# Macaron block on one core's 512 tokens: tables built on the chip, loads in twelve pieces on two queues, v in its final layout, q/k splits on GpSimd, the last feed-forward in three chunks

### What does this kernel compute?

```python
# per sequence: x is (512, 128)
x = x + 0.5 * ffn(layernorm(x))          # front
x = x + attn(layernorm(x))
x = x + 0.5 * ffn(layernorm(x))          # back

def ffn(x):      # weights are int32, scaled by 1/127; hidden width 384
    return (silu(x @ wg.T) * (x @ wu.T)) @ wd.T

def attn(x):     # 16 query heads, 4 key/value heads of 8; causal
    q, k, v = x @ Wq + bq, x @ Wk + bk, x @ Wv + bv
    out = softmax(mask(q @ k.T / sqrt(8))) @ v
    out = layernorm(out) * ln_g + ln_b
    return out @ Wo + bo
```

### What was edited?

- The constants are no longer loaded. The identity, its fp16 copy, the two masks and the spread table are built by GpSimd and VectorE; the padded k and v weights, the bias rows and the head patterns are filled from small arrays. The input arrays are now `x`, `wg`, `wu`, `wd`, `wq`, `small`, `bias`, `wkv` and `wo`; nine loads go over SyncE's queue and three over ScalarE's (x1, x2, x3).
- Warm-up matmuls have 256 columns instead of 512, and there are 19 instead of 11. The order of every engine's steps is new.
- k and v are separate steps. v is computed with the tokens as the stationary operand, in eight matmuls of 64 columns that write 32 rows each, directly in the layout of `mix`; VectorE's transpose is gone.
- For tiles 2 and 3, the split of q and k in high and low halves is on GpSimd, from fp32 copies that ScalarE writes.
- The last tile's back feed-forward is in three chunks of 128 columns, each with gate and up in one bank, then Silu on ScalarE instead of tanh, one VectorE multiply instead of two passes, and its third of the down projection; a third table load on ScalarE stands ahead of it.

```diff
+++ PE_ORDER
+    warm.0/7 warm.1/7 warm.2/7 warm.3/7 warm.4/7 warm.5/7 warm.6/7 warm.7/7 warm.8/7 warm.9/7 warm.10/7 warm.11/7 warm.12/7
+    warm.13/7 warm.14/7 turn.ln1.0/1 warm.15/7 warm.16/7 turn.ln1.1/0 gate.front.0/2 up.front.0/5 warm.17/7 gate.front.1/4
+    up.front.1/0 turn.ln1.2/6 down.front.0.0/5 turn.ln1.3/4 down.front.1.0/2 gate.front.2/6 up.front.2/5 gate.front.3/0
+    up.front.3/3 bias.0/4 down.front.2.0/1 turn.ln2.0/2 down.front.3.0/5 turn.ln2.1/6 k.0/1 q.0/3 k.1/4 q.1/6 v.0/2 q_spread.0/3
+    q_spread.1/0 wo_mean.0/1 turn.ln2.2/5 scores.0.2/4 scores.0.0/2 scores.0.3/3 scores.1.2/0 scores.0.1/6 turn.ln2.3/1 q.2/2
+    k.2/5 k.3/1 q.3/6 scores.1.5/2 mturn.0/4 scores.1.6/1 scores.1.3/3 scores.1.1/5 q_spread.2/0 scores.1.4/2 scores.1.7/6
...
+    gate_up.back.3.0/0 gate_up.back.3.1/4 gate_up.back.3.2/5 down.back.2.0/1 down.back.3.0/0 down.back.3.1 down.back.3.2
...
+++ SCALAR_ORDER
+    gate_weights.0 high.ln1.0 up_weights.0 high.ln1.1 silu.front.0 down_weights.0 silu.front.1 high.ln1.2 high.ln1.3 q_weights.0
+    silu.front.2 silu.front.3 bo_all.0 turned.ln2.0 turned.ln2.1 k_high.0 q_high.0 k_high.1 q_high.1 v_copy.0 spread_copy.0
+    spread_copy.1 turned.ln2.2 turned.ln2.3 q_high.2 k_high.2 k_high.3 m_rows.0 q_high.3 exp_table.0 spread_copy.2 v_copy.1
+    v_copy.2 v_copy.3 exp.0.2 m_rows.1 spread_copy.3 exp.1.3 exp.1.6 exp.1.0 exp.0.1 exp.1.1 exp.1.5 exp.1.4 exp.1.2 o_copy.1
...
+    turned.inner.3 tanh.back.0 tanh.back.2 silu_table.0 high.ln3.3 silu.back.3.0 silu.back.3.2 silu.back.3.1
...
+++ POOL_ORDER
+    masks.2 masks.0 var_eps.ln1.0 power.ln1.0 var_eps.ln1.1 power.ln1.1 var_eps.ln1.2 power.ln1.2 var_eps.ln1.3 ident16.0
+    power.ln1.3 pair.0 spread.0 v_weights.0 k_weights.0 masks.1 spread.1 var_eps.ln2.0 power.ln2.0 var_eps.ln2.1 power.ln2.1
+    carry.0 carry.1 var_eps.ln2.2 power.ln2.2 var_eps.ln2.3 k_diag.0 power.ln2.3 k_diag.1 q_split.2 q_rest.2 k_split.2 k_split.3
+    k_rest.2 q_split.3 k_rest.3 carry.3 carry.2 q_rest.3 k_diag.2 k_diag.3 var_eps.inner.1 power.inner.1 var_eps.inner.0
...
-            load(0)
-            load(1)
-            sp.dma_start(wgu_i[:, :], wgu).then_inc(gu_loaded, 16)
-            sp.dma_start(wd_i[:, :], wd).then_inc(down_loaded, 16)
-            load(2)
-            sp.dma_start(params16[:, :], packed16).then_inc(consts_loaded, 16)
-            load(3)
+            sp.dma_start(x_rows[:, 0, :], x[0:P, :]).then_inc(landed["x0"], 16)
+            sp.dma_start(wg_i[:, :], wg).then_inc(landed["wg"], 16)
+            sp.dma_start(wu_i[:, :], wu).then_inc(landed["wu"], 16)
+            sp.dma_start(wd_i[:, :], wd).then_inc(landed["wd"], 16)
+            sp.dma_start(wq_f[:, :], wq).then_inc(landed["wq"], 16)
+            sp.dma_start(small_s[:, :], small).then_inc(landed["small"], 16)
+            sp.dma_start(wkv_f[:, :, :], wkv).then_inc(landed["wkv"], 16)
+            sp.dma_start(bias_f[0:BIAS_ROWS, :], bias).then_inc(landed["bias"], 16)
+            sp.dma_start(wo_f[:, :], wo).then_inc(landed["wo"], 16)
...
+            def gate_up(f, i, c):
+                pe.wait_ge(*after("low", ffn_ln[f], i))
+                if f == "front":
+                    pe.wait_ge(*after("gate_weights", 0))
+                    pe.wait_ge(*after("up_weights", 0))
+                ps = begin("gate_up", f, i, c, known=[("low", ffn_ln[f], i)])
+                hidden(ps[:, 0:P], wg_s, f, i, [c])
+                return hidden(ps[:, P:2 * P], wu_s, f, i, [c])
...
-                for k in range(*FFN_PARTS[f, i][c]):
+                for k in [c] if (f, i) in SPLIT else range(CHUNKS):
...
-            def kv(i):
+            def k(i):
                 pe.wait_ge(*after("turned", "ln2", i))
-                pe.wait_ge(*after("bkv_low", 0))
-                pe.wait_ge(consts_loaded, 16)
-                ps, a = begin("kv", i, known=[("turned", "ln2", i)]), PACK["wkv"][0]
-                part(ps[:, 0:3 * P], bias_rows[:, :], par16("groups"), start=True)
-                for n in range(3):
-                    last = part(ps[:, P * n:P * n + P], params[:, a + P * n:a + P * n + P], turned["ln2"][:, i, :])
+                pe.wait_ge(*after("k_weights", 0))
+                pe.wait_ge(*after("bias_low", 0))
+                pe.wait_ge(rows_zeroed, 1)
+                ps = begin("k", i, known=[("turned", "ln2", i)])[:, 0:P]
+                part(ps, bias16[:, 0:P], ones16[:, :], start=True)
+                return part(ps, wk_s[:, :], turned["ln2"][:, i, :])
+            def v(i):
+                pe.wait_ge(*after("turned", "ln2", i))
+                pe.wait_ge(*after("v_weights", 0))
+                pe.wait_ge(*after("bias_low", 0))
+                pe.wait_ge(*after("pair", 0))
+                ps = begin("v", i, known=[("turned", "ln2", i)])[:, 0:P]
+                part(ps, pair_rows[:, :], bias16[:, P:2 * P], start=True)
+                for u in range(2):
+                    for s in range(2):
+                        for b in range(IN_PAIR):
+                            r, tokens = KB * (IN_PAIR * s + b), WIDE * u + KB * s
+                            last = part(ps[r:r + KB, WIDE * u:WIDE * u + WIDE], turned["ln2"][:, i, tokens:tokens + KB], wv_s[:, b, :, :])
                 return last
...
+            act.dma_start(x_rows[:, 1, :], x[P:2 * P, :]).then_inc(landed["x1"], 16)
+            act.dma_start(x_rows[:, 2, :], x[2 * P:3 * P, :]).then_inc(landed["x2"], 16)
+            act.dma_start(x_rows[:, 3, :], x[3 * P:4 * P, :]).then_inc(landed["x3"], 16)
...
+            def silu(f, i, c=None):
+                if c is None:
+                    act.wait_ge(*after("gate", f, i))
+                    return activate(ffn[f]["h"][:, i, :], bank("gate", f, i)[:, 0:HIDDEN], ACT.Silu, scale=SILU_SCALE)
+                act.wait_ge(*after("gate_up", f, i, c))
+                return activate(ffn[f]["h"][:, i, P * c:P * c + P], bank("gate_up", f, i, c)[:, 0:P], ACT.Silu, scale=SILU_SCALE)
...
-                act.wait_ge(*after("k_low", i))
-                for half in range(2):
-                    r = slice(WIDE * half, WIDE * half + WIDE)
-                    last = copy(v_turned[r, i, :, :, :],
-                                bank("kv", i)[r, P:3 * P].rearrange("p (a u s c) -> p a u s c", a=PAIRS, s=2, c=KB)[:, :, :, half, :])
-                return last
+                act.wait_ge(*after("v", i))
+                return copy(v_diag[:, 2 * i:2 * i + 2, :, :].rearrange("p u a e -> p (u a e)"), bank("v", i)[:, 0:P])
...
+            v.memset(ones[:, :], 1.0).then_inc(ones_set, 1)
+            v.memset(bias16[:, :], 0.0)
+            v.memset(wk_s[:, :], 0.0)
+            v.memset(wv_s[:, :, :, :], 0.0)
+            v.memset(ones16[:, :], 1.0).then_inc(rows_zeroed, 1)
...
-            def v_diag_(i):
-                dve.wait_ge(*after("v_copy", i))
-                return v.transpose(v_diag[:, :, 2 * i:2 * i + 2, :], v_turned[:, i, :, :, :])
...
+                if (f, i) in SPLIT:
+                    dve.wait_ge(*after(silu_of(f, i), f, i, c))
+                    part, ups = slice(P * c, P * c + P), bank("gate_up", f, i, c)[:, P:2 * P]
+                else:
+                    dve.wait_ge(*after(silu_of(f, i), f, i))
+                    dve.wait_ge(*after("up", f, i))
+                    part, ups = slice(0, HIDDEN), bank("up", f, i)[:, 0:HIDDEN]
+                return v.tensor_tensor(F["hu"][:, i, part], F["h"][:, i, part], ups, ALU.mult)
...
+            pool.wait_ge(ones_set, 1)
+            g_.affine_select(ident[:, :], ones[:, :], [[-1, P]], ALU.is_equal, 0.0, 0, 1).then_inc(ident_built, 1)
...
+            def ident16_(_):
+                pool.wait_ge(ident_built, 1)
+                return g_.tensor_copy(ident16[:, :], ident[:, :])
+            def masks_(n):
+                if n == 0:
+                    pool.wait_ge(zeroed, 1)
+                    return g_.affine_select(mask_s[:, :].rearrange("p (g k) -> p g k", k=KB), warm[:, 0:P].rearrange("p (g k) -> p g k", k=KB),
+                                            [[0, G], [1, KB]], ALU.is_ge, MASKED, 0, -1)
+                if n == 1:
+                    pool.wait_ge(zeroed, 1)
+                    return g_.affine_select(mask_t[:, :].rearrange("p (s b k) -> p s b k", s=2, k=KB),
+                                            warm[:, 0:P].rearrange("p (s b k) -> p s b k", s=2, k=KB),
+                                            [[-KB, 2], [0, IN_PAIR], [-1, KB]], ALU.is_ge, MASKED, 0, 1)
+                pool.wait_ge(ident_built, 1)
+                return g_.tensor_copy(eye[:, :], ident[:, 0:WIDE])
+            def pair(_):
+                pool.wait_ge(*load_of("small"))
+                shape = [P, 2, IN_PAIR, KB]
+                return g_.tensor_copy(pair_rows[:, :].rearrange("p (s b k) -> p s b k", s=2, k=KB),
+                                      par("pair").unsqueeze(1).unsqueeze(3).to_broadcast(shape))
+            def k_weights(_):
+                pool.wait_ge(*load_of("wkv"))
```

(62 more changed lines are left out.)

322 lines of the change are left out of this document (173 added, 149 removed).

### Where does the old version spend its time?

How to read it: one execution, slowest core, us unless ns; L and a number is a source line. 1 busy time by engine, 2 the same in 40 slices (tenths; PEclk the granted TensorE clock), 3 DMA queues, 4 the chain that set the end, 5 groups by cost and what they waited for, 6 DMA issues and landing times.

```text
span 68.6 us, 1988 instructions; the slowest of 8 cores (65.8 to 68.6 us)
## 1 busy us (share of the span) xinstructions
PE 61.5 (90%) x707; PEld 42.4 (62%) x707; DVE 49.4 (72%) x146; ACT 39.9 (58%) x94; POOL 20.9 (30%) x53
## 2 busy tenths in 40 slices
PE   3971999999999999999999999999999999777960
PEld 1301279999997555674456385665764986466940
DVE  1207472599969999999999999996091535898950
ACT  5100472676496958337799662989999935451200
POOL 6046900026598960006000000002509510440000
DMA  0889940000000000000000000000000000000112
GB/s 0 126 173 279 283 173 0 0 0 0 14 0 0 0 5 0 14 0 0 0 0 0 10 0 0 0 0 10 0 0 0 10 0 0 0 10 0 38 38 77
DMA packets 1593, 2.16 MB, mean 31 GB/s; under 512 B 176, under 2 KB 1072, under 8 KB 1584
## 3 DMA queue, kind: packets, MB, share of 16 engines
q1 hardware_dynamic: 1584, 2.03, 11.4%
HBM read 1.77 MB, written 0.26 MB: 30 GB/s over the span
## 4 chain that ended last, share of the span: by engine, by line
PE 74%; DVE 10%; DMA 6%; POOL 3%; issue 2%; ACT 1%; SPq 1%; DVEq 0%
PE banks L297 69%; DMA params<-packed 6%; PE banks L323 3%; DVE m_part L620 3%; DVE ln_bn L565 1%; PE banks L434 1%; DVE ln_low L579 1%; POOL ln_rstd L666 1%; POOL inner_rstd L666 1%; DVE back_hu L591 1%; ACT ln_high L470 1%; POOL ln_var L662 1%; SPq L272 1%; ACT mixed L518 1%; DVE x_att L644 1%
## 5 line engine op out<-in xcount | busy, mean ns | idle before, releaser
L514 ACT ACTIVATE probs<-banks 128x512 f32<-128x512 f32 x36 | 19.4, 648 | 4.2 <-PE banks L297 4.0
L620 DVE TENSOR_REDUCE m_part<-banks 128x4 f16<-128x512 f32 (+3 forms) x36 | 20.1, 617 | 0.3
L297 PE MATMUL banks<-k_diag,q_rows 128*128 128x512 f16 (+3 forms) x40 | 12.2, 348 | 0.0
L297 PE MATMUL banks<-q_rows,k_diag 128*128 128x512 f16 (+1 forms) x40 | 11.9, 359 | 0.1
L297 PE MATMUL banks<-probs,v_diag 128*32 128x128 f32 (+1 forms) x320 | 9.7, 265 | 0.0
L297 PEld LDWEIGHTS banks<-probs,v_diag 128*32 128x32 f32 x320 | 7.9, 110 | 1.4 <-ACT probs L514 0.7
L297 PE MATMUL banks<-ln_high,wgu_s 128*128 128x128 f16 x48 | 7.7, 253 | 0.5 <-DVE ln_low L579 0.3
L297 PE MATMUL banks<-ln_low,wgu_s 128*128 128x128 f16 x48 | 7.6, 251 | 0.0
L297 PE MATMUL banks<-masks_b 128*128 128x128 bf16 (+1 forms) x32 | 7.5, 246 | 0.0
L685 POOL TENSOR_TENSOR k_diag<-k_rows,params 128x256 f16<-128x256 f16 x8 | 5.1, 667 | 6.5 <-DVE k_rows L610 6.5
L666 POOL TENSOR_TENSOR ln_rstd<-ln_var,neg_half 128x1 f32<-128x1 f32 x12 | 6.7, 563 | 0.6
(11 more groups left out here) (81 smaller groups left out, 101.4 us busy)
## 6 DMA issues: line engine op xcount, KB each, us to landing
wgu_i<-wgu SPq DMA_DIRECT2D x1, 384.0 KB, 6.0
params<-packed SPq DMA_DIRECT2D x1, 352.5 KB, 7.0
params<-packed SPq DMA_DIRECT2D x1, 320.5 KB, 6.7
params<-packed SPq DMA_DIRECT2D x1, 256.0 KB, 4.3
out<-y SPq DMA_DIRECT2D x4, 64.0 KB, 1.6
wd_i<-wd SPq DMA_DIRECT2D x1, 192.0 KB, 6.0
params<-packed SPq DMA_DIRECT2D x1, 160.0 KB, 6.6
params<-packed SPq DMA_DIRECT2D x1, 64.0 KB, 2.1
```

The costliest lines, as they stand in the source:

```text
L297: return mm(ps, w, x, start=start, stop=True, skip_group_check=True)
L514: return activate(probs[i][:, e, :], bank("logits", i, e), ACT.Exp)
L620: return v.tensor_reduce(o, bank("scores", i, c)[:, 0:ROWS * (z - a)].rearrange("p (a u b k) -> p a b u k", a=PAIRS, b=IN_PAIR, k=KB), AX. ...
```

### How fast was the old version?

| | |
|---|---|
| median of 3 runs | 70.68 us |
| the profiled execution's own time | 70.43 us |
| its span, slowest core (0) | 68.6 us |
| spans of the eight cores | 65.8 to 68.6 us |
| busy: TensorE, VectorE, ScalarE, GpSimd | 61.5, 49.4, 39.9, 20.9 us |
| first gate matmul starts | 9.26 us |
| HBM read | 1.77 MB |

### What was expected?

TensorE was taken to bound the kernel from first gate matmul to last mix, VectorE nearly as full. Start 2.2, middle 0.8 and end 1.3 sum to 4.3 us, so 70.7 becomes 66.4 us, range 64.7 to 68.5.

### What happened to the run time?

New time over old: 0.974, so faster.

The changed kernel takes 68.75 us (median of 4 runs, 68.28 to 68.95) against 70.69 us of the kernel before on the same chip: ratio 0.974, 95% interval 0.969 to 0.978, 1.9 us faster. The forecast was 66.4 us with a range of 64.7 to 68.5: the direction was right, the size was a little under half of what was forecast, and the time lies above the range.

A forecast was written before the change was run, and what follows sets the result against it.

The forecast's parts named there:

- The first gate matmul near 6 us: Start: identity built on chip, x0 alone in front, gate weights apart; transpose near 4.9, gate matmul from 9.26, 3.2 us earlier.
- One microsecond of that lost again in stalls: Behind the earlier start: 1 us of 3.2 lost, as tiles come one after another and GpSimd has more between norms.
- the 2.2 that the start was to bring net: Start: 3.2 us from the earlier first gate matmul, less 1 us expected lost in stalls, net 2.2 us.
- 0.8 us of TensorE's time from k and v: Middle: v in narrow matmuls writing different rows side by side, 0.2 us less for each tile, 0.8 us in all.
- VectorE's relief: Middle: VectorE loses four transposes and four q and k passes, which keeps it from becoming the limit; no size given.
- 1.3 us from the last tile in chunks: End: three chunks with one multiply each mostly overlap; tanh to residual 1.4 us instead of 2.7, 1.3 us less.
- The estimate of 1.4 us from the activation to the residual: Last tile: in three chunks with one multiply each, most of the 2.7 us overlaps, leaving 1.4 us.
- The table load free or some tenths: ScalarE: the 1.28 us table load falls into idle time before the last tile's transpose, or costs some tenths.
- The way to a slower kernel, GpSimd too late for the scores of tiles 2 and 3: GpSimd's serial chain late, TensorE idles some 3 us, table load delays 1.3 us: about 71 us; slower over 1%: 0.04.

### Why was the prediction right in direction and wrong in size?

The main cause of the gain is that TensorE starts its unbroken run of work earlier. Its first gate matmul starts at 7.68 us instead of 8.90 (medians of the cores). With one wait added that puts it back to 8.96 us, and all the rest of the change kept, the kernel took 70.23 us against 68.75: 1.48 of the 1.94 us are gone. That is rather the upper end, as this run's stretch from the first gate to the first scores also grew, from 11.46 to 12.20 us. The rest of the gain is 0.5 us in the last tile, and what the attention gained (1.7 us on equal steps) less what the front feed-forward lost again (1.0 us). That the changed kernel is faster, that TensorE bounds it and that an earlier start is carried to the end was forecast and held. The sum was 4.3 us and 1.94 came; these are its terms.

- **The first gate matmul near 6 us: wrong, it was 7.7, and this is the step that cost most.** The estimate had tile 0's transpose wait for the identity and come 1.6 us earlier without it. In the kernel before the load with the identity was there at 5.44 us, and the transpose at 6.52 waited for VectorE's norm, which stood behind the statistics of tiles 1 and 2. With the identity built on the chip the transpose starts at 6.26 us, before at 6.29 (medians). The 1.22 us come from behind it: the gate weights, loaded apart from the up weights, land at 5.4 us instead of 7.1, and their cast ends at 5.9 instead of 8.65. No run puts the gate weights alone back. The estimate took tile 0's chain by itself. The forecast did say that GpSimd would be busier; it did not follow VectorE's fixed order. In the changed kernel tile 0's norm stands behind the statistics of tile 2 and tile 0's low half behind those of tile 3. These loads were issued by 1.72 us and landed at 5.65 and 7.18, beside 384 KB of weights; tile 0's rstd (the reciprocal of the deviation, which its norm needs) was ready at 4.53 and the norm ran at 5.86. With VectorE's order changed so that tiles 0 and 1 go first the first gate matmul came at 6.61 us and the time at 68.21 us. With these two loads put ahead of the weights it was 67.28 us (two runs), 1.5 us better than the changed kernel.
- **One microsecond of that lost again in stalls: it was lost, but not in stalls.** From the first gate to the first scores it is 11.46 us in the changed kernel and 11.55 before, but with 1.0 us less of the steps for q, k and v (the spread of q over its blocks included) in it, which the new order puts behind the first scores. TensorE idles only 0.15 us there. The microsecond is work: the bias step now has two fp32 matmuls and takes 0.78 us (13.97 to 14.75) where it took 0.29, a warm-up matmul takes 0.21, and two more transposes fall into the stretch (0.65 us for five, 0.42 for three). So the size of this term came out by luck. With 1.22 us at the first gate instead of 3.2, some 0.3 us are left of the 2.2 that the start was to bring net at the first scores on equal steps.
- **0.8 us of TensorE's time from k and v: wrong, nothing was saved.** A k and a v step take 0.34 + 0.52 = 0.86 us; the kv step, its bias matmul included, took 0.83. The forecast read 0.83 us for the three fp32 matmuls alone; that figure runs to their modelled end, and the next matmul starts 0.67 us after they do. The eight narrow fp32 matmuls do run side by side: all of them hold TensorE for 0.36 us, where one fp32 matmul of 128 columns holds it for 0.28. But 0.28 + 0.36 us are hardly less than 0.67, and the two bias matmuls take 0.06 + 0.16 where the one took 0.16.
- **The attention's gain was not in the sum.** From the first scores to the last mix each core needs 34.7 us instead of 35.4, although 1.0 us more of q, k and v steps stand in it; without these steps it is 31.1 instead of 32.7. VectorE was as full as TensorE there (12.90 of 13.00 us busy) and is now at 11.80 in the same window (10.6 to 12.0 over the cores). The forecast counted VectorE's relief as nothing by itself. With the q and k splits of tiles 2 and 3 back on VectorE the stretch was 36.2 us and the time 69.90. In that run TensorE waits 1.1 us for these passes, which depends on where in VectorE's order they stand, so it bounds the effect from above. The new order of every engine's steps is the rival cause of this gain; it was not tried apart from the relief, and how the gain divides stays open.
- **1.3 us from the last tile in chunks: the mechanism was right, the size was not; 0.5 us.** From the last tile's first gate matmul to its residual it is 2.76 us, and 3.24 with the old form put back, which took 69.63 us in all. The estimate of 1.4 us from the activation to the residual took the chunks as flowing without a gap. They did not: ScalarE took them as 0, 2, 1, VectorE as 0, 1, 2, with another tile's residual in between. With one order on both engines it was 1.93 us on the slowest core, where the changed kernel has 2.32, and the way from the last mix to the residual was 0.4 us shorter on every core; the timed runs (68.78 us) can't tell this from no gain. Even in order, three activations, three multiplies, a down step and its latency are 1.9 us, and not 1.4.
- **The table load free or some tenths: right.** It runs from 59.31 to 60.59 us, while ScalarE waits for tile 3's transpose until 60.80. The Trainium skill, "ScalarE: Activation LUTs", section "What ACT_TABLE_LOAD costs", gives about 1283 ns for the load and a drain of about 1380 ns besides. The load's 1.28 us agree with this trace; the drain does not show: after the load at 23.75 us ScalarE's next copy starts at 25.04, 0.01 us after its end.
- **The way to a slower kernel, GpSimd too late for the scores of tiles 2 and 3: it did not come.** From 20 to 32 us TensorE is busy 12.00 of 12.00 us on every core, though GpSimd's busy time rose from 20.9 to 25.9 us.

### What carries over to other kernels?

When a load is made earlier, follow the whole order of each engine that stands between it and the bound engine: a step that needs nothing late waits all the same behind one that does, here 1.3 us for one statistics instruction. Put the loads that many chains pass through ahead of the large ones that only one cast needs; the bytes are the same and the kernel was 1.5 us faster. If work is cut in chunks over several engines, every engine must take the chunks in the same order, and a saving is worth its size only if the matmul time is added up, since a narrower form can come out at the same sum. Where the order of steps changed, compare stretches only after adding up what stands in them: here one stretch looked unchanged and had lost 1.0 us of its steps to the next.

### What did the runs show of the hardware that was not expected?

The clock that TensorE is granted in the front feed-forward differs from core to core within one execution, and it is worth as much as the largest term above. In the profiled execution of the kernel in which both engines take the last tile's chunks in one order, cores 3 and 7 span 63.4 and 63.8 us and the other six 65.6 to 66.8; from the first gate to the first scores these two need 10.39 us and the others 11.46 to 12.59. The kernel before has it too: core 1, with all its gate and up matmuls at the upper level, needs 10.32 us there and the other seven 10.82 to 11.95. In the profiled execution of the changed kernel no core had them all at the upper level (11.21 to 11.74). Two timelines from the first of these three executions, in the same stretch, core 3 first and core 5 second:

```profile
8.41 0.22 PE L303 MATMUL banks<-ln_high,wu_s 128*128 128x128 f16 x1
8.47 0.22 PE L303 MATMUL banks<-ln_low,wu_s 128*128 128x128 f16 x1
```

```profile
8.37 0.31 PE L303 MATMUL banks<-ln_high,wg_s 128*128 128x128 f16 x1
8.47 0.31 PE L303 MATMUL banks<-ln_low,wg_s 128*128 128x128 f16 x1
```

Matmuls of 128 columns start 0.055 us apart on core 3, which is the upper level of 2.4 GHz, and 0.107 apart on core 5, the lower level of 1.2 GHz. Core 3 reaches its first q matmul at 14.55 us and core 5 at 17.34. Both ran warm-up matmuls until about 4.6 us, and these (256 columns, 0.213 us apart) stood at the lower level on both; then core 3 waited 0.78 us for tile 0's norm and core 5 1.54. On core 3 the next two warm-up matmuls, from 5.54 us on, stood 0.109 apart, the upper level; on core 5 the two at 6.40 and 6.62 still stood 0.214 apart. The shorter wait alone does not decide it: with tiles 0 and 1 normed first, core 6 waited 0.83 us and its gate matmuls from 6.67 us on stood at the lower level all the same. The granted clock of the records does not always tell it: the whole of core 5 is put at 1.000 there, warm-up matmuls included, while the changed kernel's core 5 has its dip in the slices (two at 0.5, from 8.3 to 11.6 us) and 0.81 from 7.5 to 16.6 us. As the slowest core sets the time, one core at the lower level is enough; the front at the upper level on all eight cores was not tried.
